# First attention with keys on the partitions, its probabilities as the moving operand, and its sums inverted in token rows

**Profiler page.** How to read it: one execution, slowest core, us unless ns; L and a number is a source line. 1 busy time by engine, 2 the same in 40 slices (tenths; PEclk the granted TensorE clock), 3 DMA queues, 4 the chain that set the end, 5 groups by cost and what they waited for, 6 DMA issues and landing times.

```text
span 984.7 us, 17880 instructions
## 1 busy us (share of the span) xinstructions
PE 805.4 (82%) x6050; PEld 755.5 (77%) x6050; DVE 648.2 (66%) x1129; ACT 492.6 (50%) x840; POOL 283.2 (29%) x291
## 2 busy tenths in 40 slices
PE   4899999762699999999999999991478745988860
PEld 3689898742599999999999999991357545988860
DVE  5755555568676767767777677761587765776743
ACT  1444434320466667666676666651245313776740
POOL 4100100013212213122131221204331055777740
PEclk9999999785699999999999999996589956999995
DMA  7100000012765756657566566613101014877837
GB/s 209 57 1 0 0 0 0 22 64 64 247 193 184 234 201 203 222 178 233 194 207 225 180 224 201 200 67 127 54 22 43 22 64 120 247 222 226 235 113 255
DMA packets 57040, 136.92 MB, mean 139 GB/s; under 512 B 8755, under 2 KB 25780, under 8 KB 57012
## 3 DMA queue, kind: packets, MB, share of 16 engines
q1 hardware_dynamic: 48180, 112.44, 35.7%
q0 software_dynamic: 8832, 24.13, 8.1%
HBM read 116.66 MB, written 19.89 MB: 139 GB/s over the span
## 4 chain that ended last, share of the span: by engine, by line
PE 67%; DVE 11%; DMA 6%; POOL 6%; issue 6%; ACT 3%; SPq 1%; DVEq 0%; POOLq 0%; ACTq 0%
PE ps L276 60%; DMA xr<-xm_d,gat 3%; DMA wr<-y_d 2%; POOL oha L521 2%; PE ps L1522 2%; DVE x_a L876 2%; POOL y_d L536 1%; PE ps L1399 1%; PE ps L1324 1%; DVE st_b L865 1%; POOL xr L528 1%; DVE t_lo_b L859 1%; DVE t_lo_a L859 1%; PE ps L1402 1%; DVE x_all L1229 1%
## 5 line engine op out<-in xcount | busy, mean ns | idle before, releaser
L859 DVE TENSOR_TENSOR w_lo<-wr,w_hi 128x1024 fp32r<-128x1024 f32 (+1 forms) x184 | 211.4, 1161 | 87.3 <-ACT w_hi L598 87.3
L276 PE MATMUL ps<-xe_hi,w_hi 128*128 128x256 f32 x920 | 263.1, 286 | 1.5 <-DVE xe_lo L859 1.4
L276 PE MATMUL ps<-xe_lo,w_hi 128*128 128x256 f32 x920 | 262.6, 285 | 0.0
L276 PE MATMUL ps<-xe_hi,w_lo 128*128 128x256 f32 x920 | 262.4, 285 | 0.0
L598 ACT ACTIVATE w_hi<-wr 128x1024 fp32r<-128x1024 f32 (+1 forms) x184 | 180.8, 996 | 38.4 <-DMA wr<-in_w 21.7
L536 POOL DMA_INDIRECT y_d<-ye,sca x92 | 98.5, 1071 | 328.7 <-ACT ye L726 300.9
L276 PEld LDWEIGHTS ps<-xe_hi,w_hi 128*128 128x128 f32 x920 | 179.1, 195 | 2.3 <-DVE xe_lo L859 2.3
L276 PEld LDWEIGHTS ps<-xe_lo,w_hi 128*128 128x128 f32 x920 | 179.1, 195 | 0.0
L276 PEld LDWEIGHTS ps<-xe_hi,w_lo 128*128 128x128 f32 x920 | 179.0, 195 | 0.0
L276 PE MATMUL ps<-w_hi,h_hi 128*128 128x256 f32 x460 | 134.1, 291 | 1.4 <-DVE h_lo L859 1.4
L276 PE MATMUL ps<-w_hi,h_lo 128*128 128x256 f32 x460 | 130.8, 284 | 0.0
(11 more groups left out here) (271 smaller groups left out, 1423.9 us busy)
## 6 DMA issues: line engine op xcount, KB each, us to landing
wr<-in_w SPq DMA_DIRECT2D x138, 512.0 KB, 4.4
wr<-in_w1gu SPq DMA_DIRECT2D x23, 512.0 KB, 4.7
wr<-y_d SPq DMA_DIRECT2D x16, 512.0 KB, 5.6
wr<-in_w1d SPq DMA_DIRECT2D x23, 256.0 KB
x_all<-in_x SPq DMA_DIRECT2D x4, 512.0 KB, 6.4
xn_d<-x_b SPq DMA_DIRECT2D x4, 512.0 KB, 3.0
xm_d<-x_b SPq DMA_DIRECT2D x4, 512.0 KB, 2.9
out<-x_all SPq DMA_DIRECT2D x4, 512.0 KB, 3.1
```

Of the source, the lines that this page charges most:

```text
L276: return nc.tensor.matmul(out, w, x, start=start, stop=stop, skip_group_check=True)
L859: return v.tensor_tensor(o, a, b, ALU.subtract)
```

**Timings so far.**

- time, median of 3 runs: 989.07 us
- profiled execution: time, span: 986.48 us, 984.7 us
- busy: TensorE, VectorE, ScalarE, GpSimd: 805.4, 648.2, 492.6, 283.2 us
- chain that ended last, by engine: TensorE 67%, VectorE 11%, DMA 6%, GpSimd 6%
- 25 to 50 us: TensorE busy 20.32 us, VectorE 17.67, ScalarE 10.95, granted clock 1.00
- 100 to 150 us: TensorE busy 50.00 us, VectorE 27.29, ScalarE 20.88, granted clock 1.00
- 200 to 225 us: TensorE busy 14.97 us, VectorE 15.23, ScalarE 6.30, granted clock 0.78
- 225 to 250 us: TensorE busy 7.99 us, VectorE 21.40, ScalarE 4.55, granted clock 0.50

**Computes.**

```python
# x: (2, 1024, 256), ctx: (2, 77, 256)
# layer 0 attention: 16 heads of 16, one key and value head for all
qh  = (layernorm(x) @ w_q).reshape(B, L, 16, 16).transpose(0, 2, 1, 3)
kvp = ctx @ w_kv
k, v = kvp[..., :16], kvp[..., 16:]
p   = softmax(einsum('bhid,bjd->bhij', qh, k) / 4)
x   = x + concat_heads(einsum('bhij,bjd->bhid', p, v)) @ w_concat
x   = x + moe0(layernorm(x))         # 8 experts, top 2, hidden 1024
# layer 1 attention: one head of 256, with biases
x   = x + softmax((layernorm(x) @ Wq + bq) @ (ctx @ Wk + bk).T / 16) @ (ctx @ Wv + bv)
x   = x + moe1(layernorm(x))         # 8 experts, top 2, hidden 256, and a shared one
```

**Patch.** The scores of the first attention are now made with keys on the partitions and 512 tokens (a group) as moving columns. The 16 heads are cut into units of 6, 6 and 4 heads, and a unit's key rows (462, 462 or 308) into blocks of 128 or fewer: 11 blocks a group, 44 in all, in 12 units. The negated maxima, six rows behind the queries, are part of the same contraction. To have them, "rough" scores with tokens on the partitions are made beside it, four matmuls a unit, and reduced by VectorE. ScalarE writes the exponential twice, in float32 and rounded; VectorE subtracts the two for the low part. The block's probabilities move through three matmuls of 512 columns with the values (and ones) stationary. A unit's sums are transposed to token rows, inverted, spread over 16 columns a head by GpSimd, transposed back by matmuls with the identity, copied by ScalarE and multiplied by VectorE; ScalarE and GpSimd split the result. So the projection needs no transposes, and takes three contractions of 96, 96 and 64 rows for a tile instead of two of 128. Block-placed keys and values are made by masks and not by a trip through HBM. The query projection lies in the loop, two units ahead. Transposed rows, queries and rough scores share two PSUM banks in turn. The second layer's keys and values are made after the loop. All loops of these stages are unrolled.

Each engine runs this code in its own order:

```diff
-UH = 8
-UW = UH * NKEY
-HB = UW // 2
+HG = 3
+HU = 6
+UK = HU * DH
+UM = UK + HU
+UW = HU * NKEY
 NW = -(-UW // P)
-VW = DH + 2
-WINH = 3
+NU = NG * HG
+HEADS_OF = [min(HU, HEADS - HU * (u % HG)) for u in range(NU)]
+BLOCKS_OF = [-(-h * NKEY // P) for h in HEADS_OF]
+FIRST = [sum(BLOCKS_OF[:u]) for u in range(NU + 1)]
+NBLK = FIRST[NU]
+UNIT = [u for u in range(NU) for _ in range(BLOCKS_OF[u])]
+LAG = 3
...
-        q_all = sb("q_all", [P, 4, NT * P], f32r, a0)
-        a_all = sb("a_all", [P, NT, D], f32, a0)
-        a_cur = sb("a_cur", [P, GT, D], f32, a0)
-        qc = [sb(f"qc{u}", [P, 2, P], f32r, a0) for u in range(2)]
-        pb_ = sb("pb_", [P, 2, UW], f32, a0)
-        pt_hi, pt_lo = sb("pt_hi", [P, NW, P], f32r, a0), sb("pt_lo", [P, NW, P], f32r, a0)
-        m_u = sb("m_u", [P, 2, UH], f32, a0)
-        mT = sb("mT", [UH, 2, P], f32r, a0)
-        rden = sb("rden", [P, 2, UH], f32, a0)
-        kraw = sb("kraw", [P, BATCH, UW], f32, a0)
-        k_hi, k_lo = sb("k_hi", [P, BATCH, UW], f32r, a0), sb("k_lo", [P, BATCH, UW], f32r, a0)
-        vraw = sb("vraw", [P, BATCH, NW, UH * VW], f32, a0)
-        v_hi, v_lo = (sb("v_hi", [P, BATCH, NW, UH * VW], f32r, a0), sb("v_lo", [P, BATCH, NW, UH * VW], f32r, a0))
-        ksb = sb("ksb", [DH, BATCH, NKEY], f32, a0)
-        vsb = sb("vsb", [NKEY, BATCH, VW], f32, a0)
+        q_hi, q_lo = sb("q_hi", [UM, HG, GW], f32r, a0), sb("q_lo", [UM, HG, GW], f32r, a0)
+        p32 = sb("p32", [P, 3, GW], f32, a0)
+        p_hi, p_lo = sb("p_hi", [P, 4, GW], f32r, a0), sb("p_lo", [P, 4, GW], f32r, a0)
+        top_t = sb("top_t", [P, 2, GT, HU], f32, a0)
+        den = sb("den", [HU, 2, GW], f32, a0)
+        rec = sb("rec", [P, 2, GT, HU], f32, a0)
+        wide = sb("wide", [P, 2, GT, UK], f32, a0)
+        rb = sb("rb", [UK, 2, GW], f32, a0)
+        a32 = sb("a32", [UK, 2, GW], f32, a0)
+        k_hi, k_lo = sb("k_hi", [UM, BATCH, UW], f32r, a0), sb("k_lo", [UM, BATCH, UW], f32r, a0)
+        v_hi, v_lo = sb("v_hi", [P, BATCH, NW, UM], f32r, a0), sb("v_lo", [P, BATCH, NW, UM], f32r, a0)
+        a_hi = sb("a_hi", [UK, NG, HG, GW], f32r, a0)
+        early = ExitStack()
+        ctx_rep = sb("ctx_rep", [P, KC, BATCH, UW], f32, early)
+        wk_rep = sb("wk_rep", [P, KC, UK], f32, early)
+        kraw = sb("kraw", [UK, BATCH, UW], f32, early)
+        vraw = sb("vraw", [P, BATCH, NW, UM], f32, early)
+        early.close()
+        a_lo = sb("a_lo", [UK, NG, HG, GW], f32r, a0)
...
+            def sums(u):
+                h = HEADS_OF[u]
+                act.wait_ge(pv_mm, FIRST[u + 1])
+                if u >= 2:
+                    act.wait_ge(dt_mm, u - 1)
+                copy(den[0:h, u % 2, :], ps[UK:UK + h, 3 + u % 2, :]).then_inc(dn_ok, 1)
...
+            for b in range(NBLK + 9):
+                if b - 7 in FIRST[1:]:
+                    u = FIRST.index(b - 7) - 1
+                    k = HEADS_OF[u] * DH
+                    act.wait_ge(a_ok, u + 1)
+                    copy(a_hi[0:k, u // HG, u % HG, :], a32[0:k, u % 2, :]).then_inc(a_hs, 1)
+                if b - 5 in FIRST[1:]:
+                    u = FIRST.index(b - 5) - 1
+                    k = HEADS_OF[u] * DH
+                    act.wait_ge(bc_mm, u + 1)
+                    if u >= 2:
+                        act.wait_ge(a_ok, u - 1)
+                    copy(rb[0:k, u % 2, :], ps[0:k, 5, :]).then_inc(rb_ok, 1)
+                if 1 <= b <= NBLK:
+                    u = UNIT[b - 1]
+                    k = b - 1 - FIRST[u]
+                    o = 0 if u % HG == HG - 1 else 1
+                    if k == 0 and u % HG == 0 and u // HG < NG - 1:
+                        rows_hi(u // HG + 1)
+                    if k == o and u + 2 < NU:
+                        queries_hi(u + 2)
+                if b - 3 in FIRST[1:]:
+                    sums(FIRST.index(b - 3) - 1)
+                if b < NBLK:
+                    w = width(UNIT[b], b - FIRST[UNIT[b]])
+                    act.wait_ge(s_mm, b + 1)
+                    if b >= 3:
+                        act.wait_ge(p_ls, b - 2)
+                    s.activation(p32[0:w, b % 3, :], ps[0:w, b % 2, :], ACT.Exp, scale=DH ** -0.5)
+                    if b >= 4:
+                        act.wait_ge(pv_mm, b - 3)
+                    s.activation(p_hi[0:w, b % 4, :], ps[0:w, b % 2, :], ACT.Exp, scale=DH ** -0.5).then_inc(p_ex, 1)
+                if b == 6:
+                    act.wait_ge(wc_in, 16 * 5)
...
+            def rows_lo(g):
+                for c in range(KC):
+                    dve.wait_ge(na["hi"], KC * g + c + 1)
+                    sub(q_rows(g)["t_lo"][:, c, :], ps[:, bank_of("x", KC * g + c + 1), :], q_rows(g)["t_hi"][:, c, :]
+                        ).then_inc(na["lo"], 1)
+            def queries_lo(u):
+                k = HEADS_OF[u] * DH
+                dve.wait_ge(q_hs, u + 1)
+                sub(q_lo[0:k, u % HG, :], ps[0:k, bank_of("q", u + 1), :], q_hi[0:k, u % HG, :]).then_inc(q_ls, 1)
+            def top_of(u, j):
+                h = HEADS_OF[u]
+                if u >= 2:
+                    dve.wait_ge(mt_mm, u - 1)
+                dve.wait_ge(mx_mm, GT * u + j + 1)
+                v.tensor_reduce(top_t[:, u % 2, j, 0:h],
+                                ps[:, bank_of("m", GT * u + j + 1), 0:h * NKEY].rearrange("p (h k) -> p h k", k=NKEY),
+                                AX.X, ALU.max).then_inc(mx_ok, 1)
...
+            for b in range(NBLK + 9):
+                if b < NBLK:
+                    w = width(UNIT[b], b - FIRST[UNIT[b]])
+                    dve.wait_ge(p_ex, b + 1)
+                    if b >= 4:
+                        dve.wait_ge(pv_mm, b - 3)
+                    sub(p_lo[0:w, b % 4, :], p32[0:w, b % 3, :], p_hi[0:w, b % 4, :]).then_inc(p_ls, 1)
+                if b - 4 in FIRST[1:]:
+                    u = FIRST.index(b - 4) - 1
+                    h = HEADS_OF[u]
+                    dve.wait_ge(dt_mm, u + 1)
+                    if u >= 2:
+                        dve.wait_ge(wd_ok, u - 1)
+                    v.reciprocal(rec[:, u % 2, :, 0:h],
+                                 ps[:, 5, 0:GT * h].rearrange("p (j h) -> p j h", h=h)).then_inc(rc_ok, 1)
+                if b - 5 in FIRST[1:]:
+                    u = FIRST.index(b - 5) - 1
+                    k = HEADS_OF[u] * DH
+                    dve.wait_ge(rb_ok, u + 1)
+                    if u >= 2:
+                        dve.wait_ge(a_ls, u - 1)
+                    v.tensor_tensor(a32[0:k, u % 2, :], ps[0:k, 3 + u % 2, :], rb[0:k, u % 2, :], ALU.mult).then_inc(a_ok, 1)
+                if 1 <= b <= NBLK:
+                    u = UNIT[b - 1]
+                    k = b - 1 - FIRST[u]
+                    o = 0 if u % HG == HG - 1 else 1
+                    if k == 0 and u % HG == 0 and u // HG < NG - 1:
+                        rows_lo(u // HG + 1)
+                    if k == 1 and u + 1 < NU:
+                        place_max(u + 1)
+                    if u + 2 < NU:
+                        if k == o:
+                            queries_lo(u + 2)
+                        for j in range(GT):
+                            if k == o + 1 + j // 2:
+                                top_of(u + 2, j)
+                    if k == 2 and u % HG == 0 and u // HG + 2 < NG:
+                        statistics(na, tile_of(u // HG + 2))
+                    if k == 2 and u % HG == 1 and u // HG + 2 < NG:
+                        dve.wait_ge(na["mm"], KC * (u // HG + 2))
+                        normalise(na, u // HG + 2, tile_of(u // HG + 2))
...
+            for b in range(NBLK + 9):
+                if b - 4 in FIRST[1:]:
+                    u = FIRST.index(b - 4) - 1
+                    h = HEADS_OF[u]
+                    pool.wait_ge(rc_ok, u + 1)
+                    if u >= 2:
+                        pool.wait_ge(bc_mm, u - 1)
+                    g.tensor_copy(wide[:, u % 2, :, 0:h * DH].rearrange("p j (h d) -> p j h d", d=DH),
+                                  rec[:, u % 2, :, 0:h].rearrange("p j (h o) -> p j h o", o=1).to_broadcast([P, GT, h, DH])
+                                  ).then_inc(wd_ok, 1)
+                if b < NBLK:
+                    u = UNIT[b]
+                    if u % HG == 1 and b == FIRST[u] and u // HG + 2 < NG:
+                        root(na, u // HG + 2)
+                if b - 8 in FIRST[1:]:
+                    u = FIRST.index(b - 8) - 1
+                    k = HEADS_OF[u] * DH
+                    pool.wait_ge(a_hs, u + 1)
+                    g.tensor_tensor(a_lo[0:k, u // HG, u % HG, :], a32[0:k, u % 2, :], a_hi[0:k, u // HG, u % HG, :],
+                                    ALU.subtract).then_inc(a_ls, 1)
...
+            def turn_rows(g):
+                pe.wait_ge(na["xn"], g + 1)
+                for c in range(KC):
+                    bank_free(pe, "x", KC * g + c + 1)
+                    for j in range(GT):
```

(245 more changed lines are left out.)

345 lines of the change are left out of this document (141 added, 204 removed).

**Effect.** New time over old: 1.1048, so slower.

The kernel after the change takes 1091.24 us (1089.41 to 1095.26, 10 runs) against 988.98 us (983.37 to 989.45, 10 runs): a ratio of 1.1048, 95% interval 1.1028 to 1.1069. It is 102 us slower. The forecast was slower, 1009 us, with a range to 1036 us; the time lies 55 us above that range.

A forecast was written before the change was run, and what follows sets the result against it. TensorE, the limit before, would wait for VectorE behind the exponentials: 44 blocks of 3.85 us, projection at 202 not 177 us, +25; projection gives back 8, keys cost 5: +22, less 2 for overlap. 1009 us, range 980 to 1036.

The forecast's parts named there:

- this order: Attention loop: every engine in order, so TensorE waits in most blocks for VectorE work behind the exponentials; 3.85 us a block.
- the length of a block: Attention loop: chain of 3.4 to 4.2 us a block, mean taken as 3.85; 44 blocks are 169 us.
- The last term: End of a block's chain: low part of P, 0.69 us, one or two 0.6 us operations, then the waiting matmul.
- a few us more a group: Attention loop: extra for statistics, normalisation and rows, on top of 3.4 to 4.2 us a block.
- The first term: Start of a block's chain: three score matmuls until ScalarE starts, 0.90 us.
- 15 us or more: Attention loop: added time if TensorE, with gaps in every block, is granted half its clock; outside the sum.
- The start of the loop: Blocks begin at about 27 us, since the keys need no trip through memory.
- The drain: After the last block: the last unit's sums drain in 6 us, so the projection starts at 202 us.
- The projection: After the loop: gives back about 8 us (no transposes and splits); the second layer's keys cost about 5 there.
- the 2 us that the prediction took off for waits that overlap: In the sum: 2 us less than +22 us, for blocks whose waits overlap.
- never idle in the old loop: Attention loop before: TensorE is the limit, without idle time for 137 us from first score matmul to projection.
- The other side: Loop: waits fall behind queued work, 3.0 us a block, projection starts at 165 us, time 975 us; faster given 0.21.

The follow-up runs named there:

- all the fill matmuls: Kernel after the change plus unread 512-column matmuls (8, 3, 4 and 4) just ahead of the matmuls at which TensorE waits: 1083.31 us, ratio 1.0994.

**Why the direction was right and the size wrong.**

**The main cause.** The change made TensorE wait, in most of the 44 blocks of the attention loop, for VectorE operations that stood behind the block's exponentials in VectorE's own order, though what they read was ready before. With the low part of P (the probabilities less their rounded copy) moved to the end of VectorE's turn for a block, and nothing else, the kernel takes 1011.9 us instead of 1091.2 (before the change: about 987 to 989): 79 of the 102 us. In the traces the loop is 79.8 us shorter: 47 us are waits of TensorE that went, and 32.5 us are the same matmuls in less time, at a granted clock of 0.86 instead of 0.70. One more 512-column reduction a block ahead of the low part of P adds 17.8 us, though VectorE is busy for only 40% of the loop. The prediction named this order as its reason for a slower kernel, and the runs bear that out. What failed is the size: 3.85 us a block where 5.05 were measured, and +20 us in all where +102 were.

**The step that failed: the length of a block.** The prediction took 3.85 us a block and the trace has 5.05 (34.40 to 251.62 us, 43 steps). Means over the blocks, from the timelines:

| us | predicted | after the change | with the low part of P last |
|---|---|---|---|
| score matmul to first exponential | 0.90 | 1.37 | 1.16 |
| first exponential to low part of P | 1.08 | 1.21 | 1.37 |
| low part of P to the next block's scores | 1.87 | 2.46 | 0.65 |
| a block | 3.85 | 5.05 | 3.20 |

- The last term was priced as the low part of P, one or two operations of 0.6 us and one matmul. In some blocks three operations stand behind the low part of P (the product with the inverses, the copy of the maxima, the low part of the queries, 0.68 us each), and in others much of TensorE's own work stands behind the wait, where the prediction had one matmul: in the first block of a group's third unit the bank is free only after the low part of P, the reciprocals and the first of two reductions, and then six query matmuls and the matmuls that transpose the spread sums follow at half clock, 8.39 us from 136.52 to 144.91 (lines below). The prediction put such extras at "a few us more a group" but its mean of 3.85 us is hardly above the middle of its 3.4 to 4.2 us a block.
- The first term was priced at full clock with ScalarE free. 25 of 44 blocks ran their scores at half clock, 0.43 us and not 0.23 a matmul, and ScalarE had copies of the queries or of the inverses ahead of the exponentials. The Trainium skill, page "TensorE: Matmul & The Clock Gate", section "HAM oscillation — how this bites in real kernels", describes a kernel whose waits for DMA between groups of matmuls send the clock down each time, so that every group starts slow. The waits for VectorE here were of at most 3.3 us but for one of 5.3; the granted clock of 0.67 to 0.76, with two spacings side by side, agrees with a clock that falls and rises again.
- The sum of this step: 1.20 us in 44 blocks, 53 us.

```profile
136.52 0.63 PE L283 MATMUL ps<-q_hi,k_hi 102*128 102x512 f32 x1
...
140.71 0.71 PE L283 MATMUL ps<-t_hi_a,wq_hi 128*96 128x512 f32 x1 [1.42 <-DVE top_t L975]
...
144.91 0.71 PE L283 MATMUL ps<-q_hi,k_hi 102*128 102x512 f32 x1
```

**The clock as a cause of its own.** The prediction left the lower clock out of its sum and gave it "15 us or more" as a way to the slower side. Matmuls without use in the waits raised the granted clock between 50 and 250 us from about 0.71 to 0.85, and a block still took 5.08 us: 0.17 us a block was won ahead of the exponentials, and 0.21 lost where the added matmuls stand. With the waits gone the clock rose without any added matmul, to 0.90 between 50 and 150 us. So the half clock in the loop went with the waits. The 32.5 us by which TensorE's busy time fell are the traces' measure of what it cost there; no run held the clock up and left all else as it was, so what it would cost without the waits is open.

**The start of the loop.** Predicted at 27 us, it came at 34.40: two units of queries, rough scores and maxima must pass through TensorE, ScalarE and VectorE in turn, one after the other, and each of the first eight reductions takes 0.6 us. 7 us.

**The drain.** Predicted at 6 us behind the last block. From 251.62, the last block's scores, to the projection at 264.78 are 13.2 us; without the block itself about 8. The 2 us more are the first of the second layer's key matmuls (262.78 to 264.78), which stand ahead of the projection; the drain itself was right.

**The projection.** The prediction gave back 3 us there (8 for transposes and splits, less 5 for the second layer's keys and values), and it lost 16.1. Views of the stretch from the first projection matmul to the last copy of the logits, before the change, after it, with all the fill matmuls, and with one more reduction a block (the third figure from the end is the granted clock):

```profile
178.57:221.39 42.82, 30.56 (x188) 22.89 (x188) 26.38 (x73) 11.20 (x20) 5.06 (x8) 0.86 0.15 50
...
264.78:323.69 58.91, 49.31 (x242) 35.23 (x241) 24.95 (x77) 7.19 (x15) 5.08 (x8) 0.79 0.11 36
...
267.10:318.36 51.26, 41.38 (x242) 29.63 (x241) 25.04 (x77) 7.29 (x15) 5.07 (x8) 0.93 0.12 41
...
289.43:340.89 51.46, 41.59 (x242) 29.75 (x241) 25.04 (x77) 7.29 (x14) 5.08 (x8) 0.93 0.12 42
```

The same 242 matmuls take 58.9 us at 0.79 and 51.3 to 51.5 us at 0.93, so about 7.5 of the 16 us go with the clock, and 8.6 are there even at 0.93 (before the change it was 0.86). Predicted were 3 us less than before, so 11.6 us were left out of the sum: three contractions of 96, 96 and 64 rows make 36 matmuls a group where two of 128 made 24, and at full clock a group's matmuls take 5.5 us and not 2.7 to 2.8. From the first start to the last, the four groups add up to 22.6 us with the fill matmuls and to 13.1 before the change, 9.5 us more; how much of it lies on the path was not tried. The keys and values, predicted at 5 us, take 4.65 us in this stretch at full clock (8.8 at half). So this term was mis-sized by 19 us. When the keys and values were put before the loop, the stretch only went from 58.9 to 56.2 us, at a granted clock of 0.71, and the kernel's time did not move by more than its runs spread (1088.4 against 1091.2 us). Why the projection gets 0.93 in some traces and 0.61 to 0.79 in others is open: the clock of the loop before it does not decide it (0.84 and 0.71 in the two loops ahead of 0.93, 0.70 ahead of 0.79).

**The sum.** 989 + 20 predicted, + 53 for the block, + 7 for the start, + 2 behind the last block, + 19 for the projection, is 1090, and the 2 us that the prediction took off for waits that overlap, which did not show, make 1092. The prediction also set the old projection start at 177 us where the trace has 178.57, which takes off 1.6: 1090.5, and 1091.2 was measured. Its statement that TensorE was never idle in the old loop is nearly right: four waits of 0.4 to 1.4 us stand between 41.21 and 178.57, the last of them in the row that it read.

**The other side** was put at 975 us with 3.0 us a block. The order of the kernel excluded it, and the mended order does not reach it: a block takes 3.20 us, the projection starts at 185.76 and not at 178.57, the stretch to the last copy of the logits takes 61.0 us and not 42.8, and the kernel is still 2.6% slower than before. So of the 25 us that are left, 18 lie in the projection stretch and 7 ahead of it.

**What to carry to other kernels.**

When one engine's program has a step that waits for the newest data and steps whose inputs are already there, put the ready ones first: here the same instructions in another order were worth 79 us. To price a pipeline of engines that each run in order, walk through one turn of every kind of turn, with all operations that stand ahead on each queue, and take the mean over the kinds, not over the common terms. Count also what a slower clock does to the matmuls at the head of the chain, since a chain with waits in it may be granted only half the clock, as 25 of the 44 blocks were here. And when a contraction is cut into more parts, count its matmuls again: 36 for 24 in a group were some 9 us more in a term that was booked as a gain.

**What the runs showed of the hardware.**

- 512-column matmuls on rounded float32 followed each other after 0.43 us at the lower clock and 0.23 us at the higher. The Trainium skill, page "TensorE: Matmul & The Clock Gate", section "Back-to-back issue gap", gives for a matmul by itself the columns divided by 1.2 GHz, 427 ns, and by 2.4 GHz plus 2.5 ns, 216 ns. The first agrees; the second was 0.22 to 0.24 us here. For a sustained stream the section has about 131 ns at 512 columns; no two such matmuls in these traces were closer than 0.22 us.
- 256-column matmuls of the projection at full clock started 0.12 us apart, but the two matmuls at each change between 96 and 64 rows started 0.20 to 0.23 us after the one before. So 36 matmuls took twice the time of 24, and not one and a half times (5.49 against 2.71 to 2.83 us from the first start to the last). Why was not tried.
- The kernel with the second layer's keys made early took 1078.74 to 1094.70 us in four runs, the kernel before 981.95 to 988.85 us in seven on the same chip. Why was not tried, and the other kernels with waits did not all spread so much (1106.86 to 1109.75 us with one more reduction a block); an effect below 8 us can't be told from such runs.
- The clock of one stage did not decide that of the next: the stretch from 275 to 300 us was at 1.00 with 8 matmuls that nothing reads added before the second rough score of each unit, behind a loop at 0.74, and at 0.79 in the kernel after the change, behind a loop at 0.70; with VectorE's order mended and the second layer's keys made early the loop ran at 0.91 and the projection behind it at 0.61.
